# A piecewise-linear feed-forward on one core: first tiles placed in attention's tail, the rounding moved from ScalarE to VectorE

### What is the reference?

```python
h = jnp.einsum('bsd,df->bsf', x, w1) + b1        # 256 -> 1024
h = float2fix(h, 8)                              # round to multiples of 2**-8
h = pwlin_gelu_basic(h, 8, 8)                    # linear between exact gelu at 33 points, 0.25 apart
h = float2fix(h, 8)
out = jnp.einsum('bsf,fd->bsd', h, w2) + b2      # 1024 -> 256
return float2fix(out, 8)                         # then x + tanh(g) * this
```

### Which lines change?

ScalarE's two passes (bias, rounding constant) become one VectorE operation, `fix_input`, that reads the bank and adds both. The segment, which VectorE found before, is made by ScalarE with one activation. The buffer `raw` and its semaphore go; a bank is free once `fix_input` has read it. The last attention step is written out: on each engine, work on tiles 0 to 3 stands among the steps of the last batches. The three normalised groups come at tiles 4, 6 and 8 on VectorE (6, 8 and 10 on TensorE and ScalarE) instead of 0, 1 and 2 (4, 5, 6 on TensorE and 2, 3, 4 on ScalarE). A group's sums are read, fixed, turned and added some tiles later.

```diff
                 second_k(B + 1)
                 root(5)
-                for b in range(B, 2 * B + 2):
+                for b in range(B, 2 * B + 1):
                     step(1, b)
 
-                def add_bias(k):
-                    f, p = k % FT, k % DEEP
-                    act.wait_ge(fh_made, k + 1)
-                    act.activation(raw[p], rows_ps[:, f % H_BANKS, 0:N], ACT.Identity, bias=fb1[:, f:f + 1])\
-                        .then_inc(raw_made, 1)
-
-                def fix(k):
+                def segment(k):
                     p = k % DEEP
-                    act.wait_ge(raw_made, k + 1)
+                    act.wait_ge(fixed_made, k + 1)
                     if k >= DEEP:
                         act.wait_ge(offset_made, k - DEEP + 1)
-                    act.activation(fixed[p], raw[p], ACT.Identity, bias=round_bias[:]).then_inc(fixed_made, 1)
+                    act.activation(seg[p], fixed[p], ACT.Identity, bias=round_bias[:]).then_inc(seg_made, 1)
...
                 act.wait_ge(biases_made, 2)
                 act.wait_ge(consts, 4)
-                add_bias(0)
-                fix(0)
-                for k in range(TILES):
-                    if k >= FT + LAG - 1 and (k + 1) % FT == LAG:
-                        for g in range(G):
-                            read_sum((k + 1) // FT - 1, g)
-                    if k + 1 < TILES:
-                        add_bias(k + 1)
-                        fix(k + 1)
-                    if k == 0:
+                read_sums(2 * B - 1)
+                segment(0)
+                segment(1)
+                segment_ends(0)
+                read_oT(2 * B - 1)
+                segment_ends(1)
+                for k in range(2, TILES):
+                    segment(k)
+                    if k == 2:
                         root(7)
                     segment_ends(k)
-                    if 2 <= k < 5:
-                        read_group(1, k - 2)
+                    if k in (6, 8, 10):
+                        read_group(1, (k - 6) // 2)
+                    if k >= FT and k % FT in (LAG, LAG + 1):
+                        read_sum(k // FT - 1, k % FT - LAG)
                 for g in range(G):
                     read_sum(QUADS - 1, g)
...
                     if k >= H_BANKS:
-                        pe.wait_ge(raw_made, k - H_BANKS + 1)
+                        pe.wait_ge(fixed_made, k - H_BANKS + 1)
...
-                for b in range(B, 2 * B + 2):
+                for b in range(B, 2 * B + 1):
                     step(1, b)
-                for k in range(TILES + LAG):
-                    if H_BANKS <= k < TILES:
+                turn_sums(2 * B - 1)
+                hidden_tile(2)
+                turn_o(2 * B - 1)
+                hidden_tile(3)
+                project_out(2 * B - 1)
+                for k in range(LAG, TILES + LAG):
+                    if k < TILES:
                         hidden_tile(k)
-                    if 4 <= k < 7:
-                        turn_group(1, k - 4)
-                    if k >= LAG:
-                        output_tiles(k - LAG)
-                    if k >= FT and k % FT == 6:
-                        turn_outputs(k // FT - 1)
+                    if k in (6, 8, 10):
+                        turn_group(1, (k - 6) // 2)
+                    output_tiles(k - LAG)
+                    if k >= 2 * FT and k % FT == 0:
+                        turn_outputs(k // FT - 2)
                 turn_outputs(QUADS - 1)
...
-                dve.memset(round_bias[:], ROUND).then_inc(consts, 1)
+                dve.memset(round_bias[:], SEG_ROUND - ROUND).then_inc(consts, 1)
...
                 add_eps(5, xo_steps, 7 * B)
                 invert(5)
-                for b in range(B, 2 * B + 2):
+                for b in range(B, 2 * B):
                     step(1, b)
-                read_out(2 * B - 1)
-                for piece in range(1, 5):
-                    add_to_x(2 * B - 1, piece)
-                add_eps(7, x_steps, 4 * 2 * B)
-
-                def segment(k):
-                    p = k % DEEP
-                    dve.wait_ge(fixed_made, k + 1)
+
+                def fix_input(k):
+                    f, p = k % FT, k % DEEP
+                    dve.wait_ge(fh_made, k + 1)
                     if k >= DEEP:
-                        dve.wait_ge(ends_made, 2 * (k - DEEP + 1))
-                    dve.tensor_scalar(seg[p], fixed[p], ROUND + SEG / 2, SEG_ROUND, ALU.subtract, ALU.add)\
-                        .then_inc(seg_made, 1)
+                        dve.wait_ge(seg_made, k - DEEP + 1)
+                    dve.tensor_scalar(fixed[p], rows_ps[:, f % H_BANKS, 0:N], fb1[:, f:f + 1], ROUND - SEG / 2,
+                                      ALU.add, ALU.add).then_inc(fixed_made, 1)
 
                 def offset(k):
                     p = k % DEEP
...
                     p = k % DEEP
                     dve.wait_ge(offset_made, k + 1)
                     dve.wait_ge(rise_made, k + 1)
-                    dve.scalar_tensor_tensor(out=chord[p], in0=chord[p], scalar=ROUND, in1=g1[p],
+                    dve.scalar_tensor_tensor(out=chord[p], in0=chord[p], scalar=ROUND - SEG / 2, in1=g1[p],
                                              op0=ALU.add, op1=ALU.mult).then_inc(risen, 1)
 
                 def make_chord(k):
...
                     dve.scalar_tensor_tensor(out=x[:, b:b + 2, :], in0=turned[i], scalar=tg[0:S, 3:4],
                                              in1=x[:, b:b + 2, :], op0=ALU.mult, op1=ALU.add).then_inc(x_final, 1)
 
-                for k in range(TILES + 2):
+                read_out(2 * B - 3)
+                for piece in range(1, 5):
+                    add_to_x(2 * B - 3, piece)
+                fix_input(0)
+                fix_input(1)
+                normalise_sums(2 * B - 2)
+                read_out(2 * B - 2)
+                normalise_sums(2 * B - 1)
+                for piece in range(1, 5):
+                    add_to_x(2 * B - 2, piece)
+                offset(0)
+                offset(1)
+                read_out(2 * B - 1)
+                for piece in range(1, 5):
+                    add_to_x(2 * B - 1, piece)
+                add_eps(7, x_steps, 4 * 2 * B)
+                rise(0)
+                make_chord(0)
+                for k in range(2, TILES + 2):
                     q, f = k // FT, k % FT
                     if k < TILES:
-                        segment(k)
-                    if 2 <= k:
-                        fix_hidden(k - 2)
-                    if 1 <= k <= TILES:
+                        fix_input(k)
+                    fix_hidden(k - 2)
+                    if k <= TILES:
                         rise(k - 1)
-                    if q >= 1 and k < TILES:
-                        if f == LAG:
-                            for g in range(G):
-                                fix_sum(q - 1, g)
+                    if FT <= k < TILES and f in (LAG + 1, LAG + 2):
+                        fix_sum(q - 1, f - LAG - 1)
                     if k < TILES:
                         offset(k)
-                    if k == 0:
+                    if k == 3:
                         invert(7)
-                    if k < 3:
-                        normalise_group(1, k)
-                    if 1 <= k <= TILES:
+                    if k in (4, 6, 8):
+                        normalise_group(1, (k - 4) // 2)
+                    if k <= TILES:
                         make_chord(k - 1)
-                    if q >= 1 and k < TILES and f >= 6:
-                        add_final(q - 1, f - 6)
+                    if k >= 2 * FT and f < PAIRS:
+                        add_final(q - 2, f)
```

More of the change, by code:

```diff
@@ L171, in flamingo_kernel @@
         PAIRS = QUAD // 2
-        f_w1, f_w2, wo1, bo1, oT, biased, raw, fixed, seg, g0, g1, chord, hidden, sums, y = carve(
-            (G * F, FT * C, G * C, C, G * S, C) + 6 * (DEEP * N,) + (RING_H * N, G * N, G * N))
+        f_w1, f_w2, wo1, bo1, oT, biased, fixed, seg, g0, g1, chord, hidden, sums, y = carve(
+            (G * F, FT * C, G * C, C, G * S, C) + 5 * (DEEP * N,) + (RING_H * N, G * N, G * N))
         f_w1 = f_w1.rearrange("p (g n) -> p g n", g=G)
@@ L181, in several @@
             return [piece[:, i * size:(i + 1) * size] for i in range(count)]
-        raw, fixed, seg, g0, g1, chord = [several(piece, DEEP, N) for piece in (raw, fixed, seg, g0, g1, chord)]
+        fixed, seg, g0, g1, chord = [several(piece, DEEP, N) for piece in (fixed, seg, g0, g1, chord)]
         hidden = several(hidden, RING_H, N)
@@ L293, in flamingo_kernel @@
         fh_made = sem("fh_made")
-        raw_made = sem("raw_made")
         fixed_made = sem("fixed_made")
```

### What does the profiler show before the change?

How to read it: one execution, slowest core, us unless ns; L and a number is a source line. 1 busy time by engine, 2 the same in 40 slices (tenths; PEclk the granted TensorE clock), 3 DMA queues, 4 the chain that set the end, 5 groups by cost and what they waited for, 6 DMA issues and landing times.

```text
span 940.3 us, 22316 instructions
## 1 busy us (share of the span) xinstructions
PE 884.1 (94%) x8507; PEld 635.6 (68%) x8507; DVE 648.2 (69%) x1626; ACT 463.2 (49%) x974; POOL 91.4 (10%) x73
## 2 busy tenths in 40 slices
PE   5799999999998999999999989999999999879996
PEld 4366666667567988988888746666666665545553
DVE  4769999889962433233234567898888886468997
ACT  3356576757544221111122327566665574468884
POOL 1100110010100000000000001001001000014442
PEclk9789999999988999999999979999999998899999
DMA  6767777676745434444342574565754543000001
GB/s 155 150 145 160 152 163 149 139 149 150 152 123 165 176 135 164 147 138 175 137 139 102 99 149 79 108 140 113 166 107 83 117 79 62 2 1 1 18 18 35
DMA packets 106711, 109.20 MB, mean 116 GB/s; under 512 B 22735, under 2 KB 98059, under 8 KB 106507
## 3 DMA queue, kind: packets, MB, share of 16 engines
q1 hardware_dynamic: 103291, 105.84, 46.5%
q10 hardware_dynamic: 3316, 1.95, 0.8%
HBM read 60.32 MB, written 1.64 MB: 66 GB/s over the span
## 4 chain that ended last, share of the span: by engine, by line
PE 68%; DVE 18%; ACT 5%; issue 4%; DMA 3%; SPq 0%; POOL 0%; DVEq 0%; ACTq 0%
PE st_ps L979 11%; PE rows_ps L885 8%; PE st_ps L901 7%; PE st_ps L964 6%; PE rows_ps L964 6%; PE o_ps L918 5%; DVE rowmax L1332 4%; PE st_ps L771 3%; PE st_ps L775 3%; PE o_ps L829 3%; PE a_ps L837 3%; DMA stack<-mT 2%; DVE expert_w L1605 2%; PE a_ps L868 2%; DVE expert_w L1626 2%
## 5 line engine op out<-in xcount | busy, mean ns | idle before, releaser
L1332 DVE TENSOR_REDUCE rowmax<-rows_ps 100x1 f32<-100x361 f32 x512 | 247.6, 525 | 59.7 <-PE rows_ps L885 59.1
L575 ACT ACTIVATE probs<-st_ps 128x400 f32<-128x400 f32 (+1 forms) x384 | 165.4, 511 | 112.3 <-PE st_ps L901 111.9
L885 PE MATMUL rows_ps<-stack 96*128 96x361 bf16 x512 | 135.9, 335 | 15.9 <-DVE rowmax L1332 9.1
L492 POOL TENSOR_TENSOR parts<-krest,parts 128x722 bf16<-128x722 f32 x32 | 47.5, 1483 | 728.4 <-ACT parts L548 728.4
L979 PE MATMUL st_ps<-expert_w,stack 128*100 x512 | 116.0, 379 | 0.0
L901 PE MATMUL st_ps<-stack 99*128 99x100 bf16 x1536 | 99.5, 215 | 6.9 <-DMA stack<-mT 5.3
L901 PEld LDWEIGHTS st_ps<-stack 99*128 99x128 bf16 x1536 | 87.3, 102 | 26.1 <-DMA stack<-mT 6.8
L885 PEld LDWEIGHTS rows_ps<-stack 96*128 96x128 bf16 x512 | 42.1, 101 | 92.2 <-DVE rowmax L1332 41.5
L648 ACT ACTIVATE stack<-stack 128x800 f32<-128x800 f32 x32 | 27.9, 870 | 143.1 <-DVE stack L1400 143.1
L979 PEld LDWEIGHTS st_ps<-expert_w,stack 128*100 128x100 f32 x512 | 83.0, 167 | 22.5 <-issue 0.5
L918 PE MATMUL o_ps<-probs,v 128*32 128x100 f32 (+1 forms) x3072 | 93.3, 260 | 0.0
(11 more groups left out here) (166 smaller groups left out, 1343.9 us busy)
## 6 DMA issues: line engine op xcount, KB each, us to landing
stack<-parts SPq DMA_DIRECT2D x256, 172.9 KB, 4.4
stack<-in_e_w SPq DMA_DIRECT2D x21, 1024.0 KB, 5.0
parts<-in_e_w SPq DMA_DIRECT2D x11, 1024.0 KB, 5.1
expert_w<-in_e_w SPq DMA_DIRECT2D x16, 512.0 KB, 4.6
context<-in_ctx SPq DMA_DIRECT2D x32, 192.0 KB, 3.6
context<-in_ctx SPq DMA_DIRECT2D x32, 78.8 KB, 2.9
context<-in_ctx SPq DMA_DIRECT2D x32, 64.0 KB, 2.3
expert_w<-in_f_w SPq DMA_DIRECT2D x2, 1024.0 KB, 6.5
```

Source lines behind the costliest of these rows:

```text
L492: pool.tensor_tensor(parts[n % 2][:, 5, :, S:SW], krest[:], parts[n % 2][:, 3, :, S:SW], ALU.subtract)\
L575: act.activation(probs[c % P_BUFS][0:rows, kt, :], st_ps[0:rows, kt, 0:CHUNK * S], ACT.Exp, scale=SCALE).then_inc(exp_done, 1)
L885: pe.matmul(rows_ps[:, j, 0:SC], stack[r][0:SROWS, of_head(h, 0, 128)], stack[r][0:SROWS, of_head(h, S, SC)], start=True, stop=True).then_ ...
L1332: dve.tensor_reduce(rowmax[:, h:h + 1], rows_ps[0:S, j, 0:SC], AX.X, ALU.max)\
```

### How fast was the old version?

| | before |
|---|---|
| median of 3 runs | 937.79 us (937.38 to 939.45) |
| profiled execution, own time | 942.33 us |
| its span | 940.3 us |
| TensorE busy in the span | 884.1 us (94%) |
| VectorE busy | 648.2 us (69%) |
| ScalarE busy | 463.2 us (49%) |
| GpSimd busy | 91.4 us (10%) |

### What happened to the run time?

New time over old: 0.9935, so faster.

The changed kernel takes 933.94 us (median of 14 runs), the old one 940.62 us in the same comparison (14 runs). The ratio is 0.9935 with a 95% interval of 0.9918 to 0.9952, which is 6.1 us less (4.5 to 7.7); the plain medians lie 6.7 us apart, and the text goes by the ratio.

A forecast was written before the change was run, and what follows sets the result against it. The prediction took VectorE to set the feed-forward's pace, with TensorE close behind. Gains of 1.5 us in steady tiles, 0.9 at the start and 0.4 at the end sum to 2.8 us, giving 935.0 us, between 931.5 and 938.3.

The forecast's parts named there:

- The new operation costs 0.55 us and is not held up: Feed-forward, VectorE: the operation reading the bank takes 0.55 us for 400 columns beside GpSimd, 0.2 more than an undisturbed `segment`.
- A tile falls from 2.85 to 2.78 us, over 22 tiles 1.5 us: Steady feed-forward: a tile takes about 2.78 us instead of 2.85, saving 1.5 us over some 22 tiles.
- The old hold-up was read as 0.6 us: Old kernel's steady tile: GpSimd's subtraction holds up `segment` by about 0.6 us, of 0.96 where 0.35 is undisturbed.
- over half of the hold-up comes back at `fix_hidden`: Steady feed-forward, VectorE: GpSimd starts later in the tile, and what is left of the wait moves to `fix_hidden`.
- VectorE reaches tile 2 at 834.3 us and then waits about 2.3 us for the square root's table loads; with 3.6 us for two groups' normalisation 0.9 us are left: Start: tile 2 comes 6.8 us earlier; a 2.3 us wait at tile 3 and 3.6 us of normalisations leave 0.9 us.
- 0.4 us at the end: End of the feed-forward: tiles drain sooner, a gain of 0.4 us.
- The way to the slower side, a full hold-up at `fix_hidden`: Feed-forward: GpSimd's full wait returns, tiles take 2.92 us, ending near 939.0 us; chance of slower by over 0.2%: 0.14.

### Why was the prediction right, and where its sizes were off?

The prediction was 935.0 us, between 931.5 and 938.3, faster by 2.8 us; measured were 933.94 us and a gain of 6.1 us (4.5 to 7.7). The direction and the range held; the gain was forecast at less than half of its size. That 935.0 lies so near 933.94 is in part luck: the forecast started from 937.79 us, while the old kernel took 940.62 in the comparison. From 937.79 the measured ratio gives 931.7, only just inside the range.

**The main cause.** In the old kernel VectorE's `segment`, an operation between two buffers, was held up by GpSimd's subtraction: 1.20 us in the steady part where it costs 0.35. Its place is taken by `fix_input`, which reads TensorE's bank and takes 0.62 us beside the subtraction; about 0.3 us of hold-up come back at `fix_hidden`. With that, eight feed-forward tiles follow TensorE at 22.4 us instead of VectorE at 23.4, and 3.0 of the 3.9 us between the two profiles come between tile 11 and the last of the 32 tiles, 31. That GpSimd was the brake is shown on the old kernel: with its subtraction cut from 400 to 16 columns, `segment` fell from 0.83 us on average to 0.36, eight tiles to 22.4 us, and the kernel was 0.9% faster (ratio 0.9909, 0.9876 to 0.9941). That the brake is off in the changed kernel's steady part is shown too: the same cut there leaves tiles 11 to 31 at 55.5 us. The new order without the exchange kept the old 58.5.

**The condition.** The exchange pays only because the first tiles stand among attention's last steps. With that alone undone, the steady pace stays, all else comes 6.1 us later, and the kernel takes as long as the old one (ratio 1.0011, 0.9977 to 1.0045). The exchange in the old order is slower by 1.0%, the new order with the old division of work by 0.65%; 6.9 and 5.5 us are lost by tile 11. In both traces ScalarE or TensorE waits there for a normalised group. That the places of the groups are the reason is read from these waits, and only in part: the exchange with all new places except the interleaved start is still 4.7 us behind the old kernel at tile 11. The exchange in the old order also misses the steady pace (58.8 us for tiles 11 to 31). Its trace shows why: once in eight tiles GpSimd starts 0.19 us ahead of `make_chord`, which then takes 1.40 us instead of 0.56, and `fix_input`, the segment and the next subtraction are late in turn. With the sums put back to their old places in the changed kernel, the two start together, GpSimd is the slower one, and the pace stays at 22.4 us (ratio 0.9944, 0.9914 to 0.9973). Which of the other new places moves this meeting was not isolated.

**Point by point.** *The new operation costs 0.55 us and is not held up.* Right in kind, a little low in size: 0.62 us, also beside GpSimd. The Trainium skill says the same of the kind, in "SBUF — State Buffer", section "Who interferes with whom": a VectorE instruction with at most one input in SBUF, outside the modes that use two ports, doesn't contend with GpSimd. In such a mode it does, and whichever of the two issues first blocks the other fully. The trace agrees on the first: 0.62 us on average with a full subtraction beside it, 0.63 with one cut to 16 columns.

*A tile falls from 2.85 to 2.78 us, over 22 tiles 1.5 us.* This is the mis-sized term: tiles 11 to 31 alone gave 3.0 us. Its new pace was nearly right, as eight tiles take 22.37 us, 2.80 a tile. Its base was not: 2.85 is a tile without the sums and additions, and eight old tiles with them took 23.37 us, 2.92 a tile. So a tile fell by 0.125 us and not by 0.07, which is 2.5 us in 20 tiles; where the other 0.5 of the 3.0 comes from was not traced. The way to the new pace was off as well. The old hold-up was read as 0.6 us, from the 0.96 us of `segment` that lie on the chain of waits; the operation took 1.20, a hold-up of 0.85. And by that sum over half of the hold-up comes back at `fix_hidden`, because GpSimd starts later. In the trace GpSimd started at 869.32 us, before `make_chord` had ended, so its 1.03 us covered all of the new operation, and `fix_hidden` was held up for about 0.3 us (0.67 against 0.36). VectorE's plain tile went to 2.60 us, below TensorE's 2.69, so TensorE sets the pace.

*VectorE reaches tile 2 at 834.3 us and then waits about 2.3 us for the square root's table loads; with 3.6 us for two groups' normalisation 0.9 us are left.* Tile 2 began at 834.13 us, the wait came and was 3.29 us long, and 1.4 us were left at tile 11. Two sizes were off in opposite directions. Without the two loads tile 11 comes 3.2 us earlier. Counted from the moment at which ScalarE sends off the last batch's row maxima, the lead was 6.7 us at tile 2 and 1.4 at tile 11; of the 5.3 us lost between, this leaves 2.1 us for all else, the normalisations among it, and not 3.6. The timed runs without the loads (ratio 0.9936, 0.9904 to 0.9969) are too wide to confirm it.

*0.4 us at the end.* Wrong in sign: the stretch from the last subtraction's start to the end grew from 10.92 to 11.43 us. The third group's sums are now turned and added between the last tiles; with the sums back at their old places it is 11.15 us, so about half of the growth comes from them.

*The way to the slower side, a full hold-up at `fix_hidden`.* It came once in eight tiles (0.96 us at 911.59, 0.6 more than undisturbed); the average is 0.62 us, and the pace held.

**Left open.** The terms add up to 3.9 us between the profiles, the timed runs to 6.1. The profiled execution of the changed kernel is the longest of its 14 (938.29 against a median of 933.94 us), the old one's is nearer to its median (942.33 against 940.62). The moment at which ScalarE sends off the last batch's row maxima, with the work ahead of it unchanged, differs by 9.4 us from trace to trace and by only 0.25 in the two compared (814.98 and 814.73 us), so the 2.2 us may be nothing but that spread. No run shows it.

### What carries over to other kernels?

Where VectorE and GpSimd work side by side, look which operation is held up, by what it takes on the timeline against its undisturbed cost, before counting instructions, and try to put a VectorE operation that reads a bank into GpSimd's time. A piece on the chain of waits can be shorter than the operation (here 0.96 against 1.20 us). Moving a pass from an engine that worked a tile ahead to one that doesn't takes that lead away: here group reads, sums and the first tiles had to be placed anew with it, and each half of such a change, timed alone, can say the opposite of the whole (here +1.0% and +0.65% against -0.65%). The gain ends where the next engine sets the pace, here TensorE at 22.4 us for eight tiles, and both cuts that still won time, of the table loads and of the subtraction, won it before tile 11.

### What did the runs show of the hardware?

After TensorE had stood idle for 4.04 us, the changed kernel's next four matmuls took 3.04 us where four take 1.51. This table by stretch (us, busy time and count of each engine, then granted clock, DMA share, GB/s) has the clock, at the lower of its two levels (1.2 against 2.4 GHz) for nearly the whole of the second stretch:

```profile
831.50:834.80 3.30, 0.00 (x0) 0.00 (x0) 3.13 (x9) 0.01 (x1) 0.25 (x1) 0.85 0.00 0
834.80:841.00 6.20, 6.19 (x10) 3.38 (x11) 2.92 (x7) 6.11 (x9) 1.03 (x1) 0.53 0.00 1
841.00:846.00 5.00, 3.94 (x11) 1.63 (x10) 5.00 (x12) 1.88 (x4) 1.92 (x2) 1.00 0.00 0
```

VectorE waited 3.29 us for gelus in that time, so it probably cost little; no run tests it. Where VectorE and GpSimd both work between buffers, either can lose: in the old kernel `make_chord` was held up to 1.41 us (0.56 alone) in some tiles, starting 0.4 us behind GpSimd at 850.14, and GpSimd's subtraction took 1.36 us on most tiles where it took 1.03 undisturbed, starting 0.1 us behind `make_chord` at 859.26. A ScalarE table load took 1.28 us and the next function began within 0.02 us of its end.
